# Second layer: feed-forward norm and transposes moved to the projection block, the first head's bias stored and loaded from ScalarE's queue, four expansions ahead of the scores

### Which function is being tuned?

```python
xn = layernorm(x)
# attention with clipped relative positions (-64..64)
q, k, v = xn @ Wq.T + bq, xn @ Wk.T + bk, xn @ Wv.T + bv
logits = q . k + q . embK[idx]          # idx = clip(j - i, -64, 64) + 64
w = softmax(logits)
s = (w . v + w . embV[idx]) @ Wo.T + bo
# feed-forward, F = 512, weights dequantised
h = (xn - mean) * rsqrt(var + 1e-5) * gamma + beta
y = silu(h @ w1 + fc1_bias)             # "expansions": 4 chunks m of 128 features, 2 halves g of 512 tokens
z = y @ w2 + fc2_bias                   # "contractions": 8 token tiles
g = silu(xn + 0.5 * z)
x = x + s * g
```

### What was edited?

VectorE's normalisation (into `c.rolled`), TensorE's transposes (into PSUM banks 0 and 1) and ScalarE's keep of them move from the start of the attention block to the end of the projection block. Head 0's bias is stored, waited for and loaded from ScalarE's queue there; head 1's store moves from the projection block to the head of SyncE's list in the attention block, ahead of the keys of head 1. The four expansions of the first half come before step 0, the others and the contractions two to three steps earlier. GpSimd fills head 1's bias before the loop over heads instead of in it, and ScalarE's load of Exp's table moves from step 7 to step 5.

```diff
-    def store_bias(self, sp, head):
-        sp.dma_start(self.rel["bias_rows"][head % 2], self.bias_rows[head % self.NR][:, :, :]).then_inc(self.bias_stored[head % 2], 16)
-
-    def load_first_skewed(self, sp, half):
+    def store_bias(self, queue, head):
+        queue.dma_start(self.rel["bias_rows"][head % 2], self.bias_rows[head % self.NR][:, :, :]).then_inc(self.bias_stored[head % 2], 16)
+
+    def load_first_skewed(self, queue, half):
         us = slice(4 * half, 4 * half + 4)
-        sp.dma_start(self.first_skewed[:, us, :], self.rel["bias_skewed"][0][:, us, :]).then_inc(self.bias_loaded[half], 16)
+        queue.dma_start(self.first_skewed[:, us, :], self.rel["bias_skewed"][0][:, us, :]).then_inc(self.bias_loaded[half], 16)
...
             self.keep_bias(act, *divmod(n, 2))
+            if n == 1:
+                act.wait_ge(self.side_freed, 2)
+                self.store_bias(act, 0)
+        act.wait_ge(self.bias_stored[0], 16)
+        for half in range(2):
+            self.load_first_skewed(act, half)
+
+    def normalise(self, dve):
+        nc = self.nc
+        dve.wait_ge(self.ffn_root, 1)
+        nc.vector.reciprocal(self.rstd[:, :], self.rstd[:, :]).then_inc(self.ffn_var, 1)
+        dve.wait_ge(self.ffn_var, 2)
+        for t in range(NT):
+            nc.vector.tensor_scalar(self.c.rolled[:, t, :], self.c.xn[:, t, :], self.mv[:, t, 0:1], self.rstd[:, t:t + 1],
+                                    ALU.subtract, ALU.mult).then_inc(self.ffn_normed, 1)
+
+    def first_turns(self, pe):
+
+        for g in range(NC):
+            pe.wait_ge(self.ffn_normed, 4 * (g + 1))
+            for x in range(4):
+                last = self.nc.tensor.transpose(self.c.psum[:, g, x * P:(x + 1) * P], self.c.rolled[:, 4 * g + x, :], self.c.ident[:, :])
+            last.then_inc(self.ffn_turned, 1)
+
+    def keep_turn(self, act, g, gamma, beta):
+        act.wait_ge(self.ffn_turned, g + 1)
+        self.nc.scalar.activation(self.c.xnT[:, g * CH:(g + 1) * CH], self.c.psum[:, g, :], ACT.Identity, scale=gamma, bias=beta)\
+            .then_inc(self.ffn_turn_kept, 1)
...
-        normed = probsT[2].rearrange("p (t d) -> p t d", t=NT)
...
-        ffn_steps = {0: ["turn 0"], 1: ["turn 1", "up 0 0", "up 0 1"], 2: ["up 0 2", "up 0 3"], 3: ["up 1 0"], 4: ["up 1 1"],
-                     5: ["up 1 2", "down 0 0"], 6: ["up 1 3"], 7: ["down 0 1"], 8: ["down 0 2"], 9: ["down 0 3"],
-                     10: ["down 1 0", "down 1 1"], 11: ["down 1 2"], 12: ["down 1 3"]}
+        ffn_steps = {-1: ["up 0 0", "up 0 1", "up 0 2", "up 0 3"], 0: ["up 1 0"], 1: ["up 1 1"], 2: ["up 1 2", "down 0 0"],
+                     3: ["up 1 3"], 4: ["down 0 1"], 5: ["down 0 2"], 6: ["down 0 3"], 7: ["down 1 0"], 8: ["down 1 1"],
+                     9: ["down 1 2"], 10: ["down 1 3"]}
...
-            skew_bias(1)
+            early.store_bias(sp, 1)
             keys(1)
             query(2)
+            skew_bias(1)
...
             fill_bias(0, 1)
+            spread_bias(1)
+            fill_bias(1, 0)
             pool.wait_ge(ffn_normed, NT)
             nc.gpsimd.tensor_tensor(c.xn[:, :, :], c.xn[:, :, :], rows_bias(ffn["b2"], NT), ALU.add).then_inc(ffn_based, 1)
-            spread_bias(1)
+            fill_bias(1, 1)
             for head in range(HB + 2):
                 if head < HB:
                     mask_left(head, 0)
-                if head + 1 < HB:
+                if 0 < head < HB - 1:
                     fill_bias(head + 1, 0)
                 if head < HB:
                     split_max(head)
                     values(head)
-                if head + 1 < HB:
+                if 0 < head < HB - 1:
                     fill_bias(head + 1, 1)
                 if head + 2 < HB:
                     spread_bias(head + 2)
...
-            def ffn_turn(g):
-                pe.wait_ge(ffn_normed, 4 * (g + 1))
-                for x in range(4):
-                    last = nc.tensor.transpose(turned_bank[g][:, x * P:(x + 1) * P], normed[:, 4 * g + x, :], c.ident[:, :])
-                last.then_inc(ffn_turned, 1)
-
             def ffn_expand(g, m):
-                pe.wait_ge(ffn_turn_kept, NC)
                 after(pe, ffn_up_kept, FK * g + m - 1)
...
+            for work in ffn_steps[-1]:
+                ffn_work(*work.split())
             for n in STEPS:
...
-            def ffn_norm():
-                nc.vector.reciprocal(rstd[:, :], rstd[:, :]).then_inc(ffn_var, 1)
-                dve.wait_ge(ffn_var, 2)
-                for t in range(NT):
-                    nc.vector.tensor_scalar(normed[:, t, :], c.xn[:, t, :], mv[:, t, 0:1], rstd[:, t:t + 1],
-                                            ALU.subtract, ALU.mult).then_inc(ffn_normed, 1)
...
-            ffn_norm()
             for n in STEPS:
                 for g in range(NC):
-                    if n == (10, 13)[g]:
+                    if n == (8, 12)[g]:
...
+            for work in ffn_steps[-1]:
+                ffn_keep(*work.split())
             for n in STEPS:
-                if n == 7:
+                if n == 5:
                     nc.scalar.activation(table[:, :], c.ident[:, 0:1], ACT.Exp).then_inc(exp_table, 1)
...
-                    head = head_at(n, offset) if n != 5 else None
-                    if n == 7 and half == 0:
-                        head = 0
-                    if head is not None:
+                    if (head := head_at(n, offset)) is not None:
...
                 early.first_products(pe)
+                early.first_turns(pe)
...
                 early.first_keeps(act)
+                for g in range(NC):
+                    early.keep_turn(act, g, w["l1_gamma"][:, 0:1], w["l1_beta"][:, 0:1])
+                act.wait_ge(early.ffn_turn_kept, NC)
...
                     split.part_steps(dve, n)
+                early.normalise(dve)
                 dve.wait_ge(table, 8)
...
                 split.store_steps(sp, drams, range(2, 3))
-                sp.wait_ge(early.side_freed, 2)
-                early.store_bias(sp, 0)
                 sp.wait_ge(split.stored, split.store_count())
                 sp.wait_ge(early.helpers_made, 2)
                 early.load_keys(sp, 0)
-                sp.wait_ge(early.bias_stored[0], 16)
-                early.load_first_skewed(sp, 0)
-                sp.wait_ge(early.side_freed, 4)
-                early.store_bias(sp, 1)
-                early.load_first_skewed(sp, 1)
                 sp.wait_ge(emb_stored, 16 * NPART)
```

More of the change, by code:

```diff
@@ L304, in __init__ @@
         self.ffn_root = c.sem(ctx, f"{tag}_ffn_root")
+        self.ffn_normed = c.sem(ctx, f"{tag}_ffn_normed")
+        self.ffn_turned = c.sem(ctx, f"{tag}_ffn_turned")
+        self.ffn_turn_kept = c.sem(ctx, f"{tag}_ffn_turn_kept")
     def load_query(self, sp, head):
@@ L399, in attention_band_phase @@
         q, k_first, k_last, v, bias_rows = early.q, early.k_first, early.k_last, early.v, early.bias_rows
-        below, ident, none, mv, rstd = early.below, early.ident, early.none, early.mv, early.rstd
+        below, ident, none = early.below, early.ident, early.none
         probsT = [c.sb(ctx, f"{tag}_probsT{j}", [P, S], F32)[:, :] for j in range(NP - 2)]
@@ L422, in attention_band_phase @@
         exp_table = c.sem(ctx, f"{tag}_exp_table")
-        ffn_var, ffn_root = early.ffn_var, early.ffn_root
-        ffn_normed = c.sem(ctx, f"{tag}_ffn_normed")
+        ffn_normed = early.ffn_normed
         ffn_based = c.sem(ctx, f"{tag}_ffn_based")
-        ffn_turned = c.sem(ctx, f"{tag}_ffn_turned")
-        ffn_turn_kept = c.sem(ctx, f"{tag}_ffn_turn_kept")
         ffn_up = c.sem(ctx, f"{tag}_ffn_up")
@@ L784, in ffn_work @@
             def ffn_work(kind, g, m=0):
-                if kind == "turn":
-                    ffn_turn(int(g))
-                elif kind == "up":
+                if kind == "up":
                     ffn_expand(int(g), int(m))
@@ L1878, in _ @@
                 dve.wait_ge(v_kept, 2 * NC + 1)
-                dve.wait_ge(early.ffn_root, 1)
             @block.sync
```

### What did one profiled run look like?

The page is one execution under the profiler, slowest core; times in us unless marked ns, Lnnn a source line. Parts: engine busy times, 40 slices in busy tenths (PEclk is TensorE's granted clock), DMA queues, the critical chain, the costliest instruction groups (busy, mean ns, idle before and its releaser), DMA issues. The chain is left out here.

```text
span 857.9 us, 18265 instructions; the slowest of 8 cores (848.3 to 857.9 us)
## 1 busy us (share of the span) xinstructions
PE 750.3 (87%) x6665; PEld 435.9 (51%) x6665; DVE 611.7 (71%) x1063; ACT 566.8 (66%) x1129; POOL 293.0 (34%) x468
## 2 busy tenths in 40 slices
PE   3599999999997438999999999999679869999867
PEld 2363333333334214655565566555447647777645
DVE  3578878888834846988888888893257728888833
ACT  4648778778785425789989889988445525555421
POOL 1450000000000533445445545632010356777400
PEclk9899999999998658999999999999869969999959
DMA  2311433554300273676577677652000132222000
GB/s 62 98 51 38 145 116 107 177 164 117 90 15 1 72 217 94 175 220 194 165 224 204 175 197 224 175 139 49 1 28 8 54 97 54 61 57 56 21 1 6
DMA packets 118850, 88.96 MB, mean 104 GB/s; under 512 B 22433, under 2 KB 106377, under 8 KB 118761
## 3 DMA queue, kind: packets, MB, share of 16 engines
q1 hardware_dynamic: 114617, 86.50, 35.5%
q10 hardware_dynamic: 4144, 1.30, 0.7%
HBM read 56.18 MB, written 31.23 MB: 102 GB/s over the span
## 5 line engine op out<-in xcount | busy, mean ns | idle before, releaser
L1370 DVE TENSOR_REDUCE l_att_negmax<-psum 128x1 f32<-128x1024 f32 x128 | 156.7, 1225 | 46.4 <-PE psum L1278 46.2
L1426 ACT ACTIVATE l_att_probsT<-psum 128x512 f32<-128x512 f32 x256 | 148.7, 597 | 39.7 <-PE psum L1300 38.0
L825 DVE TENSOR_REDUCE l_att_negmax<-psum 128x1 f32<-128x1024 f32 x128 | 156.7, 1225 | 4.4
L878 ACT ACTIVATE l_att_probsT<-psum 128x512 f32<-128x512 f32 x156 | 94.2, 607 | 13.0 <-PE psum L692 12.6
L1300 PE MATMUL psum<-l_att_qb,l_att_kb 75*128 75x512 bf16 x256 | 97.5, 384 | 0.5 <-ACT l_att_probsT L1426 0.3
L1316 PE MATMUL psum<-l_att_probsT,l_att_v 128*32 128x256 f32 x1024 | 81.6, 391 | 0.3 <-issue 0.2
L1278 PE MATMUL psum<-l_att_ka,l_att_qa 72*128 72x512 bf16 x256 | 76.5, 380 | 0.6 <-ACT l_h L1103 0.6
L823 DVE TENSOR_TENSOR psum<-psum,l_att_bias 128x256 f32<-128x256 f32 (+1 forms) x128 | 52.5, 410 | 32.5 <-PE psum L668 23.8
L2636 ACT ACTIVATE l_probs<-psum,l_negmax 128x1024 f32<-128x1024 f32 x32 | 35.7, 1115 | 59.7 <-DVE l_negmax L2515 59.7
L890 ACT ACTIVATE l_att_windows<-psum,l_att_negmax 128x256 f32<-128x256 f32 (+1 forms) x128 | 60.3, 471 | 10.2 <-DVE l_att_negmax L825 10.2
L668 PE MATMUL psum<-l_att_k_last,l_att_q 72*128 72x512 bf16 (+4 forms) x208 | 53.6, 321 | 10.2 <-DMA l_att_k_last<-l_k_last_dram 8.8
(11 more groups left out here) (406 smaller groups left out, 1630.0 us busy)
## 6 DMA issues: line engine op xcount, KB each, us to landing
l_att_bias<-l_bias_scratch SPq DMA_DIRECT2D x32, 512.0 KB, 6.4
l_band_scratch<-l_att_windows SPq DMA_DIRECT2D x128, 80.0 KB, 3.1
l_bias_scratch<-l_att_bias_rows SPq DMA_DIRECT2D x16, 512.0 KB, 5.4
l_att_band<-l_band_scratch SPq DMA_DIRECT2D x16, 512.0 KB, 4.9
l_bias_scratch<-l_fill SPq DMA_DIRECT2D x8, 384.0 KB
l_band_scratch<-l_fill SPq DMA_DIRECT2D x8, 384.0 KB
l_att_qa<-l_q_dram SPq DMA_DIRECT2D x16, 144.0 KB
l_att_ka<-l_k_dram SPq DMA_DIRECT2D x16, 144.0 KB
```

What stands on the lines that cost most here:

```text
L825: nc.vector.tensor_reduce(negmax[head % 2][:, u:u + 1], flat, AX.X, ALU.max, negate=True).then_inc(maxed, 1)
L878: nc.scalar.activation(probsT[n % NP][:, half * CH:(half + 1) * CH], turned_bank[half], ACT.Exp).then_inc(probs_ready[half], 1)
L1370: nc.vector.tensor_reduce(negmax[j][:, u:u + 1], score_bank[s % 2].rearrange("p a n -> p (a n)"), AX.X, ALU.max, negate=True).then_inc(max ...
L1426: nc.scalar.activation(probsT[s % NP][:, h * CH:(h + 1) * CH], turned_bank[h], ACT.Exp).then_inc(probs_ready[h], 1)
```

### What were the times without the change?

| what | value |
|---|---|
| device time, median of 3 runs | 857.74 us (855.86 to 858.56) |
| the profiled execution's own time | 859.6 us |
| its span, slowest core (all cores 848.3 to 857.9) | 857.9 us |
| PE busy | 750.3 us (87%) |
| DVE busy | 611.7 us (71%) |
| ACT busy | 566.8 us (66%) |
| POOL busy | 293.0 us (34%) |
| PEclk over the span, core 0 | 0.936 |

### What happened to the run time?

Run time went down by 0.58%.

The changed kernel takes 853.37 us (median of 22 runs) against 858.17 us for the kernel before in the same series: ratio 0.9942, 95% interval 0.9922 to 0.9963, so about 5.0 us faster. The profiled execution took 851.8 us, its slowest core spans 850.1 us, all cores 842.2 to 850.1.

The account below looks back on a forecast made before the run. TensorE was taken to bound the second layer's attention from step 13, with nothing saturated ahead of it. Gains of 1 us at step 0 and 7.7 in the ramp sum to 8.7: 857.7 - 8.7 = 849.0 us, range 845.5 to 854.0.

Parts of the forecast that it names:

- The attention block starts 2.5 us earlier: End of the projection block: normalisation fits VectorE's idle time, all engines leave near 308.5 instead of 311.03, about 2.5 us won.
- the strongest way to the other side: ScalarE waits for head 0's stored bias, block ends at 311, expansions delay scores, head 1's bias late: 860 us; slower 0.04.
- Step 0's bias add comes 1 us earlier: Start of the attention block: after four expansions the add comes near 315.4 instead of 316.47, counted as 1 us won.
- The price of 6 us: Ahead of the first scores: four expansions cost some 6 us, partly while the keys are still landing.
- VectorE's waits of 4.3 us at step 2 and 3.2 us at step 8 go, 7.7 us in the ramp: Steps 0 to 13: waits of 4.32 and 3.21 us go, plus some tenths per step; 7.7 us counted.
- the bound that was named: Ramp to step 13: VectorE's 22.15 us and TensorE's work keep the 33.53 us from falling under about 25.
- Time won ahead of step 13 reaches the end, because TensorE bounds from there: Second layer's attention from step 13: TensorE busy 48.37 of 50 us at clock 1.00, so earlier gains should reach the end.

### Why was the prediction right in direction and range, and where it failed?

The measured gain of about 5.0 us (ratio 0.9942, 0.9922 to 0.9963) has one main cause: the first thirteen steps of the second layer's attention, the ramp, take 24.55 us instead of 33.66 (median of the cores), because the feed-forward's transposes, the first half's expansions and Silu's table load no longer stand between the scores of those steps, and Exp's table load has moved to where it holds nothing up. About half of it is lost again: 3.4 us in the steps 13 to 24, mostly because TensorE's clock is granted at half for 6.8 to 13.7 us from just ahead of step 13, and 1.3 us in a later step 0. The prediction said 8.7 us and 849.0 us; the time, 853.37 us, lies in its range near the upper end. Term by term, 1 us won at the start became 1.3 us lost, 7.7 us in the ramp became 9.1, and a loss of 3.4 us that had no term came behind it. That the range held is in part luck: the ramp's surplus of 1.4 us hid some of the two misses.

**The attention block starts 2.5 us earlier.** Mis-sized: 0.4 us. The prediction read the end of the projection block off the slowest core, where SyncE's last bias load held its queue for 3.25 us (1.97 to 2.90 on the others); that core's block began 27.70 us after its projection started, the median core's 26.54. And it gave no time to what ScalarE now waits for: its own bias store takes 4.8 us to land, and the keeps of the transposes stand behind that wait in ScalarE's order. That wait had been named as the strongest way to the other side, with a block that ends no earlier than before; it took most of the gain and not all. The rest of that way, a late bias of head 1 at step 8, did not come.

**Step 0's bias add comes 1 us earlier.** Wrong in sign: 1.3 us later. Four expansions ahead of the scores take 6.05 us, most of it at the half clock. With the old feed-forward steps put back, and so no expansions ahead, the add came 0.8 us sooner, but still 0.5 us later than before the change, gated by the bias that GpSimd fills. That bias was ready 31.4 us after the start of the projection block before the change, 31.8 in the changed kernel and 32.0 without the expansions ahead (medians of the cores): moving its store and loads to ScalarE's queue did not bring it sooner, so no add could come 1 us earlier. The price of 6 us was foreseen; the 2.5 us to pay for it were not there.

**VectorE's waits of 4.3 us at step 2 and 3.2 us at step 8 go, 7.7 us in the ramp.** Right: both waits went, and the ramp won more, 9.1 us. It ended at the bound that was named, VectorE's busy time (22.71 of 24.56 us). With only the normalisation, the transposes and the bias traffic moved, and the old schedule of feed-forward steps, the ramp took 30.61 us and the kernel no measurable time less (ratio 0.9999, 0.9969 to 1.0029); so the moves carry 3.1 us and the schedule 6.1. A part of the 6.1 us may be the clock: in the changed kernel it was full 1.2 to 2.1 us ahead of step 0's add on every core, in the kernel with the moves only 1.9 to 4.7 us behind it on seven; no run separates this from the order of the work. The wait at step 8 was not due to GpSimd's order alone: with only that put back the ramp stayed at 24.60 us. It returned, with 3.20 us, in the kernel that had the old feed-forward steps, the old order on GpSimd and Exp's table at step 7. In that trace, as before the change, VectorE waits for a bias that GpSimd fills behind a masking, the masking waits for what ScalarE prepares with Exp, and ScalarE does that right behind the table's load. No run put back the table alone. The Trainium skill, in "ScalarE: Activation LUTs", section "What ACT_TABLE_LOAD costs", gives about 1283 ns for the load; the traces agree with 1.28 us. Its place in the order went with a longer wait, the 3.20 us, than its length.

**Time won ahead of step 13 reaches the end, because TensorE bounds from there.** This is the step that failed. It took TensorE's pace after step 13 as given, at a granted clock of 1.00, and had no term for what the change does to it. Steps 13 to 24 went from 21.05 to 24.47 us. On all eight cores the clock falls to half (1.2 GHz) 1.8 to 2.8 us before step 13's add, for 6.8 to 13.7 us. Pulling the contractions forward left steps 11 and 12 with little work for TensorE (1.99 us busy of 3.40). With twelve matmuls put into those two steps and nothing else changed, six of eight cores kept the full clock, and the three of them without a late load took 21.06 or 21.07 us for steps 13 to 24. With the contractions back at their old steps the fall left step 13 and came in the ramp instead, where it cost 1.5 us. The Trainium skill, in "TensorE: Matmul & The Clock Gate", section "Part 1: The HAM clock gate", says that the throttled state is the default and that activity releases it. The traces agree in that the fall follows the thin steps wherever they were put; they also show that release can be slow, as the clock stayed at half for up to 13.7 us with TensorE busy 13.49 of them, on one core of the kernel in which head 4's query load was issued early.

The shorter ramp also left less time for head 4's query load and head 0's band load before TensorE needs them: on one core the query load was issued 1.4 us behind step 13's add, where it had been 0.3 us ahead. With steps 11 and 12 filled, TensorE waited for one or both by 0.6 to 2.7 us on five of eight cores. With the query issued early and the steps filled, no core had a fall near step 13, waits for the band of up to 3.2 us and for the row maxima of up to 1.5 us were left, and the median of the steps 13 to 24 was 21.89 us. So the clock is the larger part of the loss (2.2 of 3.4 us went with the filler alone) and late transfers the smaller.

None of these repairs gave a time that can be told from the changed kernel's: the ratios were 0.9942 with the contractions late, 0.9946 with the steps filled, 0.9969 with the query early and 0.9930 with both, against 0.9942, with intervals of 0.3% and more on each side. So the causes are shown in the stages and not in the timed result. The filled kernels spent 1.6 us more in the steps 24 to 127, with waits for query loads. The kernel with the query early alone lost more there, 2.2 us, although its steps 13 to 24 were hardly faster; where these waits come from stays open. What amount of work keeps the clock is open as well: before the change core 2 was as thin over steps 6 to 8 (2.08 us busy of 3.40, then 2.20) and kept it, while four other cores fell to half for 3.4 us just behind step 8's add.

### What carries over to other kernels?

Work pulled forward empties the place that it came from. If that place lies just ahead of a stretch bound by TensorE, its clock can fall there and be paid for at that stretch's full price; leave some work, or filler, in the last steps before the bound, and check the whole time, as here the filler won its stage and not the kernel. A stall that goes also takes away time in which transfers landed, so look at every load issued in the shortened stretch. And read stage ends off the median core, not off the slowest one's trace.

### What did the runs show of the hardware?

In the changed kernel the clock fell to half with no gap of TensorE longer than 0.77 us in the thin steps of core 1. On other cores it stayed there for up to 13.7 us although TensorE was busy almost throughout, as on core 4 of the kernel with the early query:

```profile
335.70:349.40 13.70, 13.49 (x66) 8.10 (x66) 10.05 (x14) 9.32 (x19) 7.73 (x11) 0.50 0.78 222
```

In three of the later kernels (steps filled, GpSimd's order put back, query early) cores 4 to 7 also show a short stretch at 0.81, a grant between the two levels, for 3.5 to 4.9 us in the ramp; core 5 of the kernel with the steps filled:

```profile
321.00:324.50 3.50, 3.02 (x24) 2.56 (x25) 2.70 (x4) 3.44 (x7) 1.78 (x2) 0.82 0.57 138
```

It cost the ramp at most 0.3 us (24.55 to 24.87 us).
